# Identity matmuls with unread results ahead of four norms and ahead of the first scores of layer two

## The edit

`keep_clock` issues matmuls of the identity with itself (128x128, float32) into PSUM columns that nothing reads before they are written again, and without a wait or a semaphore. Eight stand ahead of the first wait for `h` in the norms of four stages (`l1a_`, `l2a_`, `l2x_`, `l3a_`), and sixteen ahead of the wait for the packed parts of head 0 in the causal attention. The other norms pass `idle=0` and are as before.

```diff
+def keep_clock(m, out, count):
+    for _ in range(count):
+        m.nc.tensor.matmul(out, lhsT=m.ident[:], rhs=m.ident[:], start=True, stop=True)
+
+
-def norm_tensor(m, pe, n):
+def norm_tensor(m, pe, n, idle=0):
 
     nc = m.nc
+    keep_clock(m, m.psum[:, 7 * HALF:7 * HALF + P], idle)
     for t in range(TILES):
         pe.wait_ge(m.h_ready, TILES * n + t + 1)
...
         def natural(i):
             b, base, tile, h = self.head(i)
+            if i == 0 and self.causal:
+                keep_clock(self.m, self.bank(0)[:, 0:P], 16)
             if b == 0 and h == i:
...
# softmax_attention
-            norm_tensor(m, pe, n)
+            norm_tensor(m, pe, n, idle=8 if self_attn else 0)
...
# feature_attention, context_mixing, gated_recurrence, each
-            norm_tensor(m, pe, n)
+            norm_tensor(m, pe, n, idle=8)
```

## What the kernel has to compute

```python
def _layernorm(x, axis=-1, eps=1e-05):
    m = jnp.mean(x, axis=axis, keepdims=True)
    v = jnp.var(x, axis=axis, keepdims=True)
    return (x - m) / jnp.sqrt(v + eps)
# layer two's attention, 16 heads of 16 features
q, k = _apply_rope(q, sin, cos), _apply_rope(k, sin, cos)
scores = jnp.einsum('bhqk,bhsk->bhqs', q, k) / jnp.sqrt(jnp.asarray(dk, x.dtype))
scores = jnp.where(causal, -jnp.inf, scores)
attn = jax.nn.softmax(scores, axis=-1)
out = jnp.einsum('bhqs,bhsv->bqhv', attn, v).reshape(B, S, H * dk)
```

## Where the time went without the edit

| | |
|---|---|
| median of 3 runs | 1597.41 us (1597.08 to 1599.62) |
| the profiled execution's own time | 1593.85 us |
| its span | 1592.0 us |
| mean granted TensorE clock | 0.875 of full speed |
| TensorE matmul busy | 1123.6 us (71%) |
| VectorE busy | 1060.9 us (67%) |
| GpSimd busy | 573.4 us (36%) |
| ScalarE busy | 495.7 us (31%) |

### One profiled run, no edit

How to read it: one execution, slowest core, us unless ns; L and a number is a source line. 1 busy time by engine, 2 the same in 40 slices (tenths; PEclk the granted TensorE clock), 3 DMA queues, 4 the chain that set the end, 5 groups by cost and what they waited for, 6 DMA issues and landing times. The chain is left out here.

```text
span 1592.0 us, 21391 instructions
## 1 busy us (share of the span) xinstructions
PE 1123.6 (71%) x6057; PEld 710.5 (45%) x6058; DVE 1060.9 (67%) x1795; ACT 495.7 (31%) x957; POOL 573.4 (36%) x596
## 2 busy tenths in 40 slices
PE   7435556999408795555897987698938788867970
PEld 3212144777204673122455545576624334446860
DVE  6999965783686657998886784410345878745454
ACT  3423321333411352332211201333303346622430
POOL 0046623553565113663000042033430632205746
PEclk9779976999758997998999998899978879986995
DMA  5164337997330503432400162323520140048944
GB/s 192 31 251 145 132 107 220 313 309 273 91 89 20 140 4 132 151 139 97 158 1 0 55 145 40 104 86 111 157 81 1 37 125 3 4 148 241 334 134 122
DMA packets 139682, 195.87 MB, mean 123 GB/s; under 512 B 35632, under 2 KB 99138, under 8 KB 138316
## 3 DMA queue, kind: packets, MB, share of 16 engines
q1 hardware_dynamic: 94908, 144.01, 28.5%
q0 software_dynamic: 12704, 29.36, 6.4%
q10 hardware_dynamic: 31984, 21.44, 4.7%
HBM read 142.80 MB, written 31.72 MB: 110 GB/s over the span
## 5 line engine op out<-in xcount | busy, mean ns | idle before, releaser
L165 POOL TENSOR_SCALAR rstd<-moments 128x4 f32<-128x4 f32 x24 | 6.5, 272 | 399.4 <-DVE moments L148 399.4
L177 PE MATMUL psum<-w_ident,h 128*128 128x128 f32 x144 | 29.9, 389 | 111.4 <-DVE h L155 111.4
L558 PE MATMUL psum<-l1s_read,w_ident 128*128 128x512 f32 x128 | 65.0, 632 | 53.4 <-DVE l1s_read L623 53.4
L558 PE MATMUL psum<-l0s_read,w_ident 128*128 128x512 f32 x128 | 65.0, 631 | 53.2 <-DVE l0s_read L623 53.2
L1918 DVE TENSOR_REDUCE l3x_neg<-psum 128x2 f32<-128x512 f32 x128 | 80.8, 683 | 20.8 <-PE psum L1788 20.7
L546 POOL TENSOR_TENSOR l1s_drive<-l1s_du,l1s_bc 128x1024 f32<-128x1024 f32 x32 | 75.3, 2354 | 35.3 <-DVE psum L619 35.3
L546 POOL TENSOR_TENSOR l0s_drive<-l0s_du,l0s_bc 128x1024 f32<-128x1024 f32 x32 | 75.3, 2353 | 35.3 <-DVE psum L619 35.3
L1893 ACT ACTIVATE l3x_work<-psum 128x512 f32<-128x512 f32 x128 | 72.6, 599 | 47.4 <-PE psum L1811 47.2
L1028 POOL DMA_INDIRECT l0f_x<-l0f_h_rows,l0f_token_now x56 | 62.7, 1119 | 55.2 <-PE psum L1152 40.2
L177 PEld LDWEIGHTS psum<-w_ident,h 128*128 128x128 f32 x144 | 25.0, 200 | 118.0 <-DVE h L155 115.7
L1162 PE MATMUL psum<-l0f_w_in,l0f_xT 128*128 (+1 forms) x224 | 77.4, 469 | 0.0
(11 more groups left out here) (640 smaller groups left out, 3105.8 us busy)
## 6 DMA issues: line engine op xcount, KB each, us to landing
l0f_w_in<-in_l0f_w_in SPq DMA_DIRECT2D x56, 352.0 KB
l0s_bc<-l0s_scratch SPq DMA_DIRECT2D x16, 1024.0 KB, 5.2
l1s_bc<-l1s_scratch SPq DMA_DIRECT2D x16, 1024.0 KB, 5.1
l3f_w_in<-in_l3f_w_in SPq DMA_DIRECT2D x32, 384.0 KB
l0f_w_down<-in_l0f_w_down SPq DMA_DIRECT2D x56, 176.0 KB
l2f_w_in<-in_l2f_w_in SPq DMA_DIRECT2D x24, 352.0 KB
l0f_y_rows<-l0f_y ACTq DMA_DIRECT2D x56, 128.0 KB, 4.5
l3f_w_down<-in_l3f_w_down SPq DMA_DIRECT2D x32, 192.0 KB
```

Of the source, the lines that this page charges most:

```text
L177: ins = nc.tensor.transpose(m.psum[:, at:at + P], m.h[:, t, k * P:(k + 1) * P], m.ident[:])
L558: ins = nc.tensor.matmul(m.pair(2 + c)[:, cols], lhsT=m.ident[:], rhs=rhs[:, cols], start=start, stop=stop, skip_group_check=True)
```

## Timing with the edit

The edit hardly moved the run time (-0.27%).

The change took the median from 1597.27 us (1592.03 to 1601.42) to 1592.74 us (1588.16 to 1596.39), 17 runs each. The ratio is 0.9973 with a 95% interval of 0.9963 to 0.9983, so the kernel became 4.3 us faster, between 2.7 and 5.9. The spread of single executions, some 9 us, is twice the effect.

The account below looks back on a forecast made before the run. At the four norms TensorE's wait for VectorE's normed tiles, then half-clock transposes and projections, set the path. Gains of 1.5 us at the context mixing and 0.5 us elsewhere gave 2 us off: 1595.4 us, between 1592.6 and 1598.6.

Parts of the forecast that it names:

- The sum: Whole kernel: 1.5 us from the context mixing and 0.5 us from the rest, 2 us off, giving 1595.4 us.
- The wait named: At the four norms, the wait that ends last is TensorE's for VectorE's normed tiles; the change does not remove it.
- the means: Behind the norms' wait, transposes and projections run at half clock; the change can only win what that costs, 4 us at most.
- The price: Eight added matmuls at a norm take 1.09 us at full clock and about 1.8 us at half, fitting in the gap.
- That the clock stays low at the causal attention and the recurrence: At these norms the clock is already low; 1.8 us of added work is less than 3.67 us of transposes that left it low.
- That the context mixing holds its clock: At the context mixing's norm, the added matmuls should keep the clock up, for a gain of 1.5 us.
- the rest that gives half a microsecond together: The norms other than the context mixing's: causal attention, layer three's attention and recurrence together gain 0.5 us.
- That the wait for the DMA swallows what the sixteen ahead of the scores do: Causal attention: sixteen matmuls take 2.2 us of a 3.55 us gap and keep the clock, but a 3.10 us DMA wait swallows it.
- The strongest rival: Causal scores, from the follow-up forecasts: the sixteen matmuls there carry most of the gain, ratio about 0.998; no chance given.

## Afterwards

### Why the prediction was right in its direction and too small in its size

**The main cause.** The kernel became faster because the fillers move columns: they keep or bring back TensorE's full clock where TensorE would have waited idle for VectorE's tiles, and the identity transposes and the first projections behind the wait, which the rest of the stage waits for, run at 2.4 GHz in place of 1.2 GHz. With the same 48 fillers in the same places moving one column each, the transposes at the context mixing took 3.67 us as before, against 1.41 us for each half with full fillers of 128 columns, the mean granted clock stayed at 0.874 (0.879 with the change), and the ratio was 0.9994 +- 0.0010 against 0.9973 +- 0.0008 for the change. These two kernels are 3.4 us apart, with an uncertainty of 2 us, and differ in nothing but the columns. The measured gain was 4.3 us (2.7 to 5.9). Where in the kernel it arises is shown only in part: the four stages whose norms have fillers are 2.7 us shorter in the mean of five traced executions against six, and 1.6 us in the two that have the whole change.

**The sum, 2 us off, 1595.4 us.** Measured 1592.74 us, inside the range of 1592.6 to 1598.6, just above its lower edge. The direction was right, and the size less than half of what was measured; a gain of over 0.2% had been given a chance of 0.32 and a change within 0.2% one of 0.56. The wait named, TensorE's for VectorE's normed tiles, and the means, the clock behind it, were right. That the total fell into the range owes something to luck, as the terms were off both ways: too much at the context mixing, too little at the recurrence, and part of the gain in no term.

**The price, eight of the matmuls for 1.09 us at full clock and 1.8 us at half, was wrong.** That price was taken from eight identity transposes. A float32 matmul is issued as two MATMUL instructions and a transpose as one, so eight fillers were sixteen instructions and took 2.02 and 3.75 us. The next step rested on this price.

**That the clock stays low at the causal attention and the recurrence, because the work is too short, was wrong.** With 3.75 us of fillers there is no idle time left before the first transpose, and the clock rose during the transposes and no longer behind them. This made the first maxima of the causal attention 1.04 us earlier and the recurrence's stage 0.81 us shorter, in the means, where half a microsecond had been allowed for these two and layer three's attention together. The recurrence kept its gain. In the causal attention the 1.04 us did not get past the wait for the DMA: TensorE came back from it 57.04 and 56.82 us behind the stage's statistics in the two executions with the change and 56.56 us before, and the stage took 131.85 and 131.18 us against 132.00.

**That the context mixing holds its clock, for 1.5 us, was right at the place and too much for the stage.** The scores of that stage came 1.6 us earlier than in the kernel before in all five profiles with full fillers at the norms. But in three of the five the clock, which falls again in a later wait of the stage, came back only during the last product; that took 9.4 us in place of 7.2, and the stage was 0.5 us longer than the mean of the others. On average 0.5 us was left. The prediction followed the clock only up to the first projections; what it costs at the next fall changes with each shift of the work.

**Layer three's attention** was counted among the rest that gives half a microsecond together. In the kernel after the clock fell there all the same, later: behind 1.60 us of idle time and the transposes, the projections ran at 0.51. Over the stage nothing was gained (117.75 against 117.73 us). In the one execution of five in which the clock stayed full there, the stage took 116.65 us.

**That the wait for the DMA swallows what the sixteen ahead of the scores do was right by the traces.** They took 3.73 us at full clock, not 2.2, and still did not delay the first maximum: VectorE comes to it straight from its work on the parts, and it came 45.13 us behind the statistics with the sixteen and 45.14 us with one-column fillers in their place. They kept the clock full through the first maxima, 3.81 us for eight in place of 4.03. Then TensorE waited 4.7 us for the DMA in place of 3.1, and it came back at 57.04 and 57.12 us, the same. The half clock behind that wait lasted at least 6.7 us in one piece, where before there had been two of 3.3 us, one of them at the maxima.

**What stays open.** The times do not divide as the traces do. The norms' fillers alone gave 0.9989 +- 0.0008, or 1.8 us, the scores' alone 0.9990 +- 0.0010, one-column fillers 0.9994 +- 0.0010, both together 0.9973 +- 0.0008. That both together beat the norms' alone by 2.5 us, with an uncertainty of nearly 2, is more than the traces account for; they show the causal stage longer with the sixteen (131.85 and 131.18 us) than with one-column fillers in their place (129.44 and 128.84). The strongest rival, that the sixteen carry about half of the gain, was not shown: without full fillers at the norms they were 0.6 us faster than one-column fillers, with an uncertainty of over 2 us, and no stage of their traces is shorter for them. Nor is it refuted: by the times alone, full columns at the norms are worth 1.8 us and full columns at the scores 1.6 us, each averaged over what stands at the other place and each with an uncertainty of 1.5 us. About 2.7 of the 4.3 us have a place in the traces; 1.6 us have none. Each kernel was traced in one execution only, and the eight stages without fillers at their norms were 2.0 us longer in the executions that had wide fillers at the norms, so even the 2.7 us are uncertain by about as much.

### What to carry to other kernels

Where TensorE idles ahead of work that the whole stage waits for, unread matmuls in the gap can buy back the clock. Here those of 128 columns did and those of one column did not, and a gap that was only shortened, to 1.60 us, held the clock in one stage and not in another. Price them by their own instruction count. Follow the clock to the end of the stage, since a gain at its head can move a later fall or rise and be lost there. An effect of 0.3% in a kernel that spreads by 0.6% needs many executions and stage times over several profiles, with a control that keeps place and count and takes the work away.

### What the runs showed of the hardware that was not expected

The granted clock differs between executions in a stage that nothing changed. The first experts' stage, ahead of all fillers, had two lengths, 254.3 to 255.1 us in five profiles and 256.3 to 256.9 us in the other six. Its opening norm starts 223.56 us behind the first instruction before and after alike. The stretches behind its transposes, in the kernel before:

```profile
227.00:231.00 4.00, 3.82 (x19) 3.69 (x19) 3.71 (x18) 1.19 (x3) 1.26 (x2) 0.50 0.96 269
231.00:240.00 9.00, 6.50 (x31) 6.39 (x30) 2.46 (x29) 2.26 (x3) 0.00 (x0) 0.50 1.03 332
```

and in the kernel after:

```profile
227.00:231.00 4.00, 3.81 (x22) 3.68 (x22) 3.72 (x18) 1.42 (x3) 1.26 (x2) 0.59 1.02 276
231.00:240.00 9.00, 4.43 (x46) 4.17 (x45) 4.65 (x40) 2.03 (x3) 0.00 (x0) 0.65 1.02 340
```

The same work, begun within 0.01 us of the same moment, stayed at 0.50 in one and ran at full clock for a while in the other, and the next step of the stage came 3.0 us earlier (237.48 in place of 240.52 us), of which 2.0 us were left at its end. This is one source of the kernel's own spread, of about half the size of the effect that was being measured. The Trainium skill, page "TensorE: Matmul & The Clock Gate", section "What's actually happening", says that the monitor behind the clock runs free of the program, so that one kernel shows different numbers of slow matmuls from run to run; these rows agree.

Matmuls of one column cost TensorE nearly as much as those of 128 here (1.92 against 2.02 us for eight in float32 at full clock, about 3.55 against 3.75 us at half), and still do not hold the clock. Their weight loads are as large as those of the others. Whether these set the pace was not tried.
